# Gate products two steps ahead of use, uneven feed-forward tiles, layernorm squares between steps, and a shorter front

## The chip, the cores and the metric

The kernel runs on one core of a Trainium2 chip. The metric is the device time of one execution in microseconds. The engines are TensorE (PE), VectorE (DVE), ScalarE (ACT), GpSimd (POOL, here only an issuer of DMAs) and SyncE (SP, the issuer of most loads). Everything is fp32.

## The reference

The input x is (2, 1024, 1024): 2048 tokens of width 1024. It is layer-normalised, and two branches read the result.

```python
xn = layernorm(x)
# branch 1: a selective state space model
proj = xn @ W_in.T;  u, gate = proj[..., :2048], proj[..., 2048:]
u = silu(causal_conv4(u) + conv_b)
ts, Bm, Cm = split(u @ W_x.T, [64, 16, 16]), each rms-normalised
dt = softplus(ts @ W_dt.T + b_dt)
state = state * exp(dt * A) + (dt * u) * Bm      # scan over 1024 tokens, 2048 channels x 16 states
y = (sum_n state * Cm + u * D) * silu(gate);  s = y @ W_out.T
# branch 2: a feed-forward net 1024 -> 4096 -> 1024
g = silu(gelu(xn @ inter_w + inter_b) @ output_w + output_b)
out = x + s * g
```

## The kernel before

**Tiling.** Tokens are cut into four chunks of 512 (c = 0 to 3) and these into eight halves of 256 (h = 0 to 7, c = h // 2). Channels lie on partitions: 2048 channels are 16 tiles of 128. A half is worked through in eight steps (i = 0 to 7), each of which scans two channel tiles, called units U0 and U1.

**A unit on VectorE** (scan_first, scan_rest): dtu = dt * u (L847), twice a product of eight states with B (L823), four scans of four states (L832), twice the weighting with C (L840), the carry (L842), and the sums over states of the unit before (finish, L875 to L892), which ends in the gate's product. ScalarE makes the decays exp(dt * A) for each unit, 16 activations in four blocks, each block one scan ahead at most two buffers deep (decays, L548). GpSimd's DMAs add pairs of states (add_pair, L1041).

**Products on TensorE.** Beside the scan TensorE makes the large products, one weight tile (512 KB) at a time, streamed by SP into four buffers (weight, L282). A product is eight 128-row matmuls of 512 columns, each recorded as two. Kinds: "x" and "g" (the two halves of W_in, together "in" before), "ffn" (first layer into hid, second layer from hid), "late" (gates of chunk 0), and "out" (W_out, 256 columns, two products for one result). Four PSUM banks pm take them in turn. step_tiles(h, i) lists the tiles of a step; TensorE, SP and ScalarE follow this list, and that order is the whole schedule, there is no planner.

**Which step makes what.** An even half makes the next chunk's 16 x products (two a step), whose convolution VectorE makes in the same step and whose ssm products follow; an odd half makes the next chunk's 16 gate products and its 16 dt tiles (time steps). Each step also has four of the chunk's 64 feed-forward tiles. They come in four groups of 16: eight first-layer tiles, a gelu after each four, and eight second-layer tiles, which wait for both gelus (h_full) and are added up in DRAM through three stage buffers (partial_sum, store_partial). Out products of the half before are the last two of each step. In the last chunk (h6, h7) there is nothing of a next chunk.

**ScalarE's order in a step** (L734 to L807): carry and decays 0 and 1 of U0; evictions of the step before; carry, decays 2 and 3 of U0; evictions; dt tile 0; decays 0 and 1 of U1; evictions; decays 2 and 3 of U1; evictions, silus of convolution or gates, then dt tile 1 last. Every wait of ScalarE for a product holds up the decays behind it, and VectorE's sums for dt tile 1 (L946) are its last work of a step.

**Layernorm of chunk c + 2** lies in the odd half's steps 6 and 7: SP loads the chunk once the last first-layer tile of step 5 is done (L356, x_chunk), which holds up every load behind it in SP's queue; TensorE sums for the mean after the third tile of step 6; VectorE centres; ScalarE squares all eight tiles at the end of step 6 through two buffers, and TensorE sums the squares behind the first tile of step 7 (square_sum); the root is at the end of step 7, and VectorE normalises (L962, L964).

**The front** is the work before the first scan: layernorm of chunks 0 and 1, x products, convolution and ssm of chunk 0, then PRE_J = 4 rounds of two gate products and two time steps on VectorE and ScalarE (pre_dt). The other four rounds are made in h0, their gates as "late" products into p_out.

Of the kernel before, what the change touches and what calls it, by code (L numbers as in the profile page):

```python
# [37 lines left out]
PRE_J = 4  # L38
# [34 lines left out]
for h_ in range(NH):  # L73
    for i_ in range(NI):
        for kind_, k_ in step_tiles(h_, i_):
            W_NO[h_, i_, kind_, k_] = len(W_NO)
            if kind_ in ("in", "ffn"):
                M_NO[h_, i_, kind_, k_] = len(M_NO)
# [4 lines left out]


G_NO = {}
for h_ in range(NH):
    for i_ in range(NI):
        before_ = (h_, i_ - 1) if i_ > 0 else (h_ - 1, NI - 1)
        if before_[0] >= 0 and before_[1] % 4 >= 2:
            G_NO[(*before_, "ffn", 3)] = len(G_NO)  # L90
        if 0 < before_[0] < NH - 1:
            G_NO[(*before_, "out")] = len(G_NO)
        if i_ % 4 >= 2:
            for k_ in range(3):
                G_NO[h_, i_, "ffn", k_] = len(G_NO)
G_NO[NH - 1, NI - 1, "ffn", 3] = len(G_NO)
# [11 lines left out]
def dt_job(h, i):  # L108

    c = h // 2  # L110
    if c < NCH - 1 and h % 2 == 1 and i > 0:
        return c + 1, i - 1
    if c > 0 and h % 2 == 0 and i == 0:
        return c, NI - 1


def build(nc, xT, params, w_x, w_g, w_1, w_2, w_o, w_ssm, w_dt, outT):
# [7 lines left out]
    with ctx:  # L125
# [41 lines left out]
        yflat = yin[:, :, :, :].rearrange("p a d t -> p (a d t)").rearrange("p (d t) -> p d t", t=TC)  # L167
# [26 lines left out]
        pre_wssm_full, pre_chain, pre_exp, pre_ln = sem("pre_wssm_full"), sem("pre_chain"), sem("pre_exp"), sem("pre_ln")  # L194
        pre_stored, late_full, late_stored = sems("pre_stored", 2), sem("late_full"), sems("late_stored", 2)
# [48 lines left out]
        def ut_use(e, half, i):  # L244
            if e == 0:
                return half * NI + i
            return NI + PRE_J + (e - 1) * 2 * NI + half * NI + i

        def gate_no(e, ch):
            return ch if e == 0 else 2 * PRE_J + (e - 1) * DT + ch  # L250

        def pre_dt(j):

            b = j % 2 if j < PRE_J else 1
            return [yflat[:, 8 * b + 2 * n:8 * b + 2 * n + 2] for n in range(4)]

        def pre_buf(j):

            return (j % 2, j // 2) if j < PRE_J else (1, PRE_J // 2 + j - PRE_J)

        def late_before(h, i):
            if h == 0 and 0 < i <= PRE_J:
                return i - 1
# [14 lines left out]
        def _(sp):  # L278
# [18 lines left out]
            def scan_unit(U):  # L297
# [3 lines left out]
                if h % 2 == 0:  # L301
                    if c == 0 and j >= PRE_J:
                        sp.wait_ge(late_stored[k], 16 * (j - PRE_J + 1))
                    else:
                        sp.wait_ge(ut_stored[k], 16 * (ut_use(c, 1, j) + 1))
                    if c == 0:
                        buf, uses = pre_buf(j)
                        sp.wait_ge(pre_stored[buf], 32 * (uses + 1))
                    else:
                        sp.wait_ge(dt_stored, 16 * ((c - 1) * DT + ch + 1))  # L310
# [11 lines left out]
            for j in range(PRE_J):  # L322
                for k in range(2):
                    weight(("g", 2 * j + k), w_g[2 * j + k])
                dt_weights(0, j)
# [6 lines left out]
            for h in range(NH):  # L332
                c, half = h // 2, h % 2
                for i in range(NI):
                    s, G = i % 4, 2 * half + i // 4
# [861 lines left out]
```

## Time and profile before

| what | us |
|---|---|
| time, median of 3 runs | 3570.76 |
| lowest and highest | 3569.24, 3572.52 |
| the profiled execution: time | 3567.71 |
| the profiled execution: span from first to last instruction | 3565.9 |
| TensorE busy | 3334.5 |
| VectorE busy | 3185.0 |
| ScalarE busy | 1873.6 |

Busy time counts an instruction from its start to its end, so a pipelined TensorE can look full while instructions begin a little apart. The stretches used below begin where VectorE starts the first unit of a half or a step: h0 260.3, h1 688.0, h2 1134.8, h3 1532.1, h4 1979.6, h5 2377.5, h6 2778.9, h7 3145.3; the last scan's work ends about 3504.5, and the last products and stores follow.

### The profile page before, as it was taken

To read this page: it belongs to the slowest core of one execution; us is meant where nothing else is said; L and a number is where in the kernel's file an instruction comes from. 1 tells how busy PE (TensorE), PEld (TensorE's weight loads), DVE (VectorE), ACT (ScalarE), POOL (GpSimd) and SP (SyncE) were. 2 spreads that over 40 slices of the span, in tenths; PEclk is the share of its full clock that TensorE was granted. 3 is DMA by queue.
4 is the path that set the end of the run, shared out by engine and by line. 5 is a ranking of instruction groups with operands and counts; after the bars stand their busy time and mean duration, and the time that the engine had idled before them with its cause. 6 is when DMAs were issued, how large, how long until landed. Compare 5 with 4: busy or idle time off the path is not lost. (4 is left out here: it accounts for less than half of the span.)

```text
span 3565.9 us, 27890 instructions
## 1 busy us (share of the span) xinstructions
PE 3334.5 (94%) x8600; PEld 1634.9 (46%) x8600; DVE 3185.0 (89%) x2607; ACT 1873.6 (53%) x3635; POOL 442.8 (12%) x580
## 2 busy tenths in 40 slices
PE   8899999899999999999999999999999968787878
PEld 3344444344444455444444445444444534343436
DVE  3259999999969999999986999999999899999995
ACT  2155545476736544457764644547676544444441
POOL 0000101111101010111111101111211111111110
PEclk9999999999999999999999999999999989898989
DMA  3245555767767566687765756586867755676676
GB/s 127 99 159 155 158 157 143 208 176 188 193 169 208 157 179 168 164 229 191 193 192 151 204 162 177 153 226 183 202 174 205 202 151 151 151 208 159 168 181 182
DMA packets 239523, 624.26 MB, mean 175 GB/s; under 512 B 32400, under 2 KB 87696, under 8 KB 235280
## 3 DMA queue, kind: packets, MB, share of 16 engines
q0 software_dynamic: 68608, 212.11, 30.4%
q1 hardware_dynamic: 147152, 341.16, 28.8%
q10 hardware_dynamic: 23616, 69.22, 5.3%
q8 instruction: 69, 1.13, 0.1%
q14 instruction: 78, 0.64, 0.1%
HBM read 389.35 MB, written 105.12 MB: 139 GB/s over the span
## 5 line engine op out<-in xcount | busy, mean ns | idle before, releaser
L379 PE MATMUL pm<-xn,wts 128*128 128x512 f32 x3968 | 1748.6, 599 | 50.2 <-ACT hid L604 20.4
L379 PEld LDWEIGHTS pm<-xn,wts 128*128 128x128 f32 x3968 | 757.5, 192 | 1010.9 <-issue 979.4
L832 DVE TENSOR_TENSOR_SCAN work<-decay,work 128x1028 f32<-128x1028 f32 x512 | 1162.4, 2291 | 15.1 <-ACT decay L548 6.5
L379 PE MATMUL pm<-hid,wts 128*128 128x512 f32 x2048 | 905.5, 601 | 113.8 <-ACT hid L614 113.0
L548 ACT ACTIVATE decay<-unit,aneg 128x256 f32<-128x256 f32 x2048 | 858.4, 496 | 126.4 <-DVE work L832 123.6
L379 PEld LDWEIGHTS pm<-hid,wts 128*128 128x128 f32 x2048 | 392.7, 193 | 616.2 <-issue 498.9
L840 DVE TENSOR_TENSOR work<-work,cbc 128x2048 f32<-128x2048 f32 x256 | 587.0, 2293 | 37.4 <-DMA cbc<-bc_d 10.9
L823 DVE TENSOR_TENSOR work<-bbc,dtu 128x2048 f32<-128x2048 f32 x256 | 586.0, 2289 | 5.5 <-DMA work<-work 1.0
L1041 POOL DMA_DIRECT2D work<-work x255 | 222.7, 873 | 2636.1 <-DVE carry L842 2609.1
L379 PE MATMUL p_out<-yin,wts 128*128 128x256 f32 x1824 | 406.1, 381 | 6.6 <-issue 6.6
L379 PEld LDWEIGHTS p_out<-yin,wts 128*128 128x128 f32 x1824 | 348.3, 191 | 79.0 <-issue 34.0
L540 ACT ACTIVATE work<-carry 128x8 f32<-128x8 f32 x192 | 40.9, 213 | 601.6 <-DVE yin L887 282.7
L875 DVE TENSOR_TENSOR work<-work 128x1024 f32<-128x1024 f32 x128 | 153.6, 1200 | 0.0
L548 ACT ACT_TABLE_LOAD x115 | 147.5, 1283 | 0.7
L622 ACT ACTIVATE stage<-pm 128x512 f32<-128x512 f32 x128 | 72.3, 580 | 129.3 <-PE pm L379 124.8
L537 ACT ACTIVATE work<-zeros 128x8 f32<-128x8 f32 x64 | 13.7, 215 | 228.6 <-DVE yin L887 120.7
L907 DVE SCALAR_TENSOR_TENSOR ut<-xin,par,ut 128x512 f32<-128x512 f32 x192 | 129.9, 747 | 0.0
L904 DVE TENSOR_SCALAR ut<-xin,par 128x512 f32<-128x512 f32 x64 | 29.3, 484 | 97.2 <-ACT xin L571 92.6
L631 ACT ACTIVATE stage<-p_out 128x256 f32<-128x256 f32 x48 | 18.0, 374 | 170.3 <-DMA g_d<-stage 167.1
L1052 POOL DMA_DIRECT2D g_d<-stage x96 | 107.1, 1282 | 1.4 <-issue 1.4
L946 DVE SCALAR_TENSOR_TENSOR dtb<-dtb 128x512 f32<-128x512 f32 x48 | 33.0, 687 | 83.1 <-ACT dtb L652 83.0
L604 ACT ACTIVATE hid<-pm,par 128x512 f32<-128x512 f32 x128 | 81.6, 669 | 40.1 <-PE pm L379 40.0
(115 smaller groups left out, 1923.3 us busy)
## 6 DMA issues: line engine op xcount, KB each, us to landing
wts<-in_w SPq DMA_DIRECT2D x256, 512.0 KB, 4.5
work<-work POOLq DMA_DIRECT2D x255, 514.0 KB, 5.3
wts<-in_w_o SPq DMA_DIRECT2D x128, 512.0 KB, 3.9
unit<-spill SPq DMA_DIRECT2D x128, 384.0 KB, 4.4
wts<-in_w_x SPq DMA_DIRECT2D x64, 512.0 KB, 4.0
wts<-in_w_g SPq DMA_DIRECT2D x64, 512.0 KB, 4.1
g_d<-stage POOLq DMA_DIRECT2D x128, 256.0 KB, 7.5
spill<-ut ACTq DMA_DIRECT2D x120, 256.0 KB, 4.1
```

The source lines that it names most:

```text
L379: mm = pe.matmul(out, lhsT=wts[:, n % NW, k], rhs=rhs[:, k], start=start and k == 0, stop=stop and k == 7)
L540: act.activation(col0, carry[:, channel(U), pair_states(j)].unsqueeze(2), ACT.Copy)
L548: ins = act.activation(decay[:, block_no % 2, n, 1:], unit[:, U % NU, 0], ACT.Exp, scale=aneg[:, a:a + 1])
L604: act.activation(hid[:, 4 * s + k], pm[bank(key)][:, :], ACT.Identity, bias=col(C_B1, G * GRP + 4 * s + k))\
L622: act.activation(stage[:, n % NG], pm[bank(key)][:, :], ACT.Copy).then_inc(evacuated[bank(key)], 1)
L823: dve.tensor_tensor(pair_view(U, j, 1, TS + 1), bbc[:, pair_states(j), :], dtu[:, :].unsqueeze(1).to_broadcast([P, 2 * Q, TS]), ALU.mult). ...
L832: dve.tensor_tensor_scan(flat, decay[:, n % 2].rearrange("p n t -> p (n t)"), flat, 0.0, ALU.mult, ALU.add).then_inc(decay_free, 1)
L840: dve.tensor_tensor(pair_view(U, j, 0, TS), pair_view(U, j, 1, TS + 1), cbc[:, pair_states(j), :], ALU.mult)\
L875: dve.tensor_tensor(work[:, a, :, 0:TS], work[:, a, :, 0:TS], work[:, b, :, 0:TS], ALU.add).then_inc(folded, 1)
L907: ins = dve.scalar_tensor_tensor(out=ut[:, k], in0=xin[:, k, t:t + TC], scalar=w, in1=ut[:, k], op0=ALU.mult, op1=ALU.add)
L1041: pool.dma_start(work[:, to].rearrange("p n t -> p (n t)"), work[:, frm].rearrange("p n t -> p (n t)"), accum_op=ALU.add).then_inc(paired[ ...
L1052: pool.dma_start(g_d[m, :, toks(c)], stage[:, n % NG], accum_op=ALU.add).then_inc(staged_out[n % NG], 16)
```

## The change

- **Gates.** Of a chunk's 16 gate products, those of steps 2 to 7 are made in the chunk's own first (even) half in steps 0 to 5, two steps ahead of use; those of steps 0 and 1 in steps 6 and 7 of the odd half before (gate_job). Those in even halves go from PSUM through one silu into gx and to DRAM (gate_tile, gate_store); those in odd halves as before through ut.
- **Feed-forward tiles.** They are numbered 0 to 63 through a chunk. An even half takes [2]*6 + [4]*2 = 20 of them, an odd half [6]*6 + [4]*2 = 44; the last chunk four in each step. A gelu follows the eviction of each fourth first-layer tile.
- **Order in a step.** In odd halves, steps 0 to 5, the out products stand in the middle of the feed-forward tiles. evictions() assigns each tile one of four points of ScalarE's step, the fourth of them in the next step.
- **Stores.** GpSimd issues the stores of each point ahead of the pair add that stood before them (store_staged).
- **Layernorm squares.** Squares 0 and 1 are made at the end of step 6, the others at the first three points of step 7; TensorE's square sums follow the first four tiles of step 7, two each.
- **Front.** PRE_J = 2. Chunk 0's time steps are made by the same dt_tile as the others: four tiles in the front, two in each of h0's steps 0 to 5. Squares and square sums of chunk 1 stand ahead of the last convolution's silu and ssm products; gate product 0 stands between the ssm's close and its mean of squares. SP loads the dt weights of a round ahead of its gate weights.

```diff
+def ffn_tiles(h):
+    if h // 2 == NCH - 1:
+        return [4] * NI
+    return [2] * 6 + [4] * 2 if h % 2 == 0 else [6] * 6 + [4] * 2
+
 def step_tiles(h, i):
-    c, half, s = h // 2, h % 2, i % 4
-    ins, ffn = [("in", k) for k in range(2)], [("ffn", k) for k in range(4)]
-    if c == NCH - 1:
-        tiles = ffn
-    else:
-        tiles = ffn[:2] + ins + ffn[2:] if s == 0 else ins + ffn
-    if h == 0 and i < PRE_J:
-        tiles = tiles[:4] + [("late", 0)] + tiles[4:] + [("late", 1)]
-    return tiles + ([("out", 0), ("out", 1)] if h > 0 else [])
+    c, half = h // 2, h % 2
+    f0 = sum(ffn_tiles(h)[:i]) + half * sum(ffn_tiles(h - 1))
+    f = [("f", f0 + n) for n in range(ffn_tiles(h)[i])]
+    x, g = [("x", k) for k in range(2)], [("g", k) for k in range(2)]
+    out = [("out", k) for k in range(2)] if h > 0 else []
+    if c == NCH - 1:
+        return f[:3] + g + f[3:] + out if half == 0 and i < 6 else f + out
+    if half == 0:
+        if i == 0:
+            return g + x + f + out
+        return x + f[:1] + g + f[1:] + out if i < 6 else x + f + out
+    if i < 6:
+        n = {0: 4, 3: 2}.get(i, 3)
+        return f[:n] + out + f[n:]
+    return g + f + out
+
+def evictions(h, i):
+    points = {1: [], 2: [], 3: [], 4: []}
+    n = 0
+    for kind, k in step_tiles(h, i):
+        if (kind, k) == ("out", 0):
+            continue
+        point = [1, 2, 2, 3, 3, 4, 4, 4][n]
+        if h // 2 < NCH - 1:
+            if h % 2 == 1 and i == 3 and n == 1:
+                point = 1
+            if h % 2 == 0 and i == 0 and n == 3:
+                point = 2
+        points[point].append((h, i, kind, k))
+        n += 1
+    return points
+
+def gate_job(h, i):
+    c = h // 2
+    if h % 2 == 0 and i < 6:
+        return c, i + 2
+    if c < NCH - 1 and h % 2 == 1 and i >= 6:
+        return c + 1, i - 6
...
# SP, end of the odd half's step 5
-                        sp.wait_ge(product_done, done((h, i, "ffn", 3)))
+                        sp.wait_ge(product_done, max(done((h, i, kind, k)) for kind, k in step_tiles(h, i) if kind == "f"))
                         if c + 2 < NCH:
                             x_chunk(c + 2)
...
# TensorE, front
+            square_sum(1, p_st[1][:, :], [dtb[:, 0], dtb[:, 1]])
             ssm_products(0, NI - 1)
-            square_sum(1, p_st[1][:, :], [dtb[:, 0], dtb[:, 1]])
             ssm_close(0)
+            bank_product(("g", 0), xn[0])
             ssm_square_means(0)
...
# TensorE, layernorm
-                            if (i, n) == (7, 0):
-                                square_sum(c + 2, p_ssm[:, :], ln_sq)
+                            if i == 7 and n < 4:
+                                square_sum(c + 2, p_ssm[:, :], ln_sq, (2 * n, 2 * n + 1))
...
# ScalarE, front
             for i in range(PRE_J):
-                for k in range(2):
-                    gate_input(0, i, k, ("g", 2 * i + k))
-                gate_silu(0, i, [("g", 2 * i), ("g", 2 * i + 1)])
-                pre_dt_exp(i)
-                pre_dt_ln(i)
+                dt_tile(0, i, 0)
+                for k in range(2):
+                    gate_tile(0, i, k, ("g", 2 * i + k))
+                gate_store(0, i, [("g", 2 * i), ("g", 2 * i + 1)])
+                dt_tile(0, i, 1)
...
# ScalarE, end of a step
+                    if more and half == 0:
+                        conv_silu(c + 1, i)
+                    evict(h, i, 3)
+                    if half == 0 and (i > 0 or not more) and gate_job(h, i):
+                        gate_store(*gate_job(h, i), gate_keys)
+                    if half == 1 and gate_job(h, i):
+                        gate_silu(*gate_job(h, i), gate_keys)
```

## Rows read from the trace of the kernel before

**Rows 1.** The page's first part: busy us, share of the span, instructions.

```profile
PE 3334.5 (94%) x8600; PEld 1634.9 (46%) x8600; DVE 3185.0 (89%) x2607; ACT 1873.6 (53%) x3635; POOL 442.8 (12%) x580
```

**Rows 2.** Windows: front, h0, h1 to h5, h2, h3, h6; length, busy time by engine.

```profile
0.00:260.30 260.30, 234.54 (x519) 98.41 (x520) 100.27 (x123) 77.55 (x131) 4.66 (x12) 0.97 0.36 128
260.30:688.00 427.70, 421.42 (x973) 183.33 (x972) 412.86 (x349) 221.16 (x431) 41.73 (x54) 1.00 0.58 157
688.00:2778.90 2090.90, 2040.35 (x5310) 1000.90 (x5309) 1952.33 (x1589) 1235.99 (x2352) 290.12 (x381) 0.99 0.69 186
1134.80:1532.10 397.30, 392.97 (x1042) 196.70 (x1041) 389.54 (x328) 202.72 (x434) 42.40 (x55) 1.00 0.66 177
1532.10:1979.60 447.50, 432.95 (x1113) 208.77 (x1112) 396.77 (x319) 281.92 (x508) 74.37 (x99) 0.99 0.71 190
2778.90:3145.30 366.40, 303.14 (x809) 156.54 (x808) 351.30 (x263) 162.64 (x361) 43.59 (x57) 0.90 0.62 165
```

**Rows 3.** Windows of steps: h0's 0, 4; h1's 6; h2's 0, 6; h5's 4; h6's 0, 5.

```profile
260.30:306.10 45.80, 45.80 (x108) 20.32 (x107) 44.97 (x36) 23.85 (x55) 3.70 (x5) 1.00 0.56 156
481.50:540.70 59.20, 59.20 (x138) 25.75 (x137) 55.77 (x50) 35.09 (x67) 5.17 (x7) 1.00 0.58 165
984.30:1078.60 94.30, 88.30 (x228) 42.84 (x227) 52.45 (x47) 39.65 (x67) 7.87 (x10) 0.96 0.58 165
1134.80:1188.40 53.60, 53.60 (x141) 26.42 (x140) 52.14 (x48) 34.93 (x67) 5.50 (x7) 1.00 0.72 202
1433.90:1483.00 49.10, 49.10 (x132) 24.71 (x131) 48.20 (x43) 26.40 (x55) 4.89 (x6) 1.00 0.64 166
2575.70:2624.70 49.00, 49.00 (x127) 23.32 (x126) 47.96 (x41) 34.59 (x67) 8.65 (x13) 1.00 0.82 195
2778.90:2835.10 56.20, 53.85 (x142) 26.46 (x141) 47.39 (x39) 32.12 (x64) 6.71 (x9) 0.99 0.78 233
3012.40:3056.70 44.30, 23.89 (x64) 13.13 (x64) 43.40 (x33) 20.97 (x45) 4.02 (x5) 0.73 0.47 124
```

**Rows 4.** Timeline of PE (start, length, what, count, idle before): h1, h3, h5, h6.

```profile
996.64 9.37 PE L379 MATMUL pm<-xn,wts 128*128 128x512 f32 x16 [6.00 <-DMA wts<-in_w_g]
...
1810.44 1.12 PE L439 MATMUL p_st<-ssm,wdt 64*128 64x512 f32 x2
1811.49 14.00 PE L379 MATMUL pm<-xn,wts 128*128 128x512 f32 x32
1825.33 7.07 PE L379 MATMUL p_out<-yin,wts 128*128 128x256 f32 x32
1840.88 8.80 PE L379 MATMUL pm<-xn,wts 128*128 128x512 f32 x16 [8.48 <-DMA wts<-in_w_g]
...
2678.63 7.11 PE L379 MATMUL pm<-xn,wts 128*128 128x512 f32 x16 [1.06 <-DMA wts<-in_w_g]
...
2883.29 22.29 PE L379 MATMUL pm<-hid,wts 128*128 128x512 f32 x45 [27.64 <-ACT hid L614]
```

**Rows 5.** Timeline of DVE in the front: the second chunk is normalised.

```profile
196.49 4.43 DVE L964 TENSOR_TENSOR xn<-xn,dtb 128x4096 f32<-128x4096 f32 x1
```

**Rows 6.** Timeline of SP at the end of h1's step 5.

```profile
983.76 0.38 SPq L295 DMA_DIRECT2D xn<-in_xT  x1
...
986.69 1.34 SPq L282 DMA_DIRECT2D wts<-in_w_g  x2
```

**Rows 7.** Timeline of ACT at the end of h1's step 6.

```profile
1043.49 1.28 ACT L594 ACT_TABLE_LOAD   x1
...
1046.34 1.15 ACT L691 ACTIVATE xin<-xn 128x512 f32<-128x512 f32 x2 [0.40 <-ACT ut L594]
...
1070.71 0.67 ACT L645 ACTIVATE dtb<-p_st,par 128x512 f32<-128x512 f32 x1
```

**Rows 8.** Timeline of DVE at the end of h1's step 6.

```profile
1076.54 0.69 DVE L946 SCALAR_TENSOR_TENSOR dtb<-dtb 128x512 f32<-128x512 f32 x1 [31.26 <-ACT dtb L652]
```

More of the change, by code:

```diff
@@ L37 @@
 NG = 3
-PRE_J = 4
+PRE_J = 2
 C_CONVW = 0
@@ L87 @@
     for i_ in range(NI):
[L88 to L96, printed above, removed]
+        for point_ in range(4):
+            for key_ in leaving(h_, i_, point_):
+                if (key_[2] == "f" and key_[3] % 16 >= 8) or (key_[2] == "out" and key_[0] < NH - 1):
+                    G_NO[key_] = len(G_NO)
+assert not any(evictions(NH - 1, NI - 1)[4])
 def ssm_job(h, i):
@@ L242, in pair_states, with u_use, ut_gate_use, gx_gate_use @@
             return slice(j * 2 * Q, (j + 1) * 2 * Q)
[L244 to L263, printed above, removed]
+        def u_use(e, j):
+            return j if e == 0 else NI + (e - 1) * (NI + 2) + j
+        def ut_gate_use(e, j):
+            return NI + (e - 1) * (NI + 2) + NI + j
+        def gx_gate_use(e, j):
+            return j if e == 0 else NI + (e - 1) * (NI - 2) + j - 2
         def staged_before(h):
@@ new lines, in hidden_tile @@
+            def hidden_tile(key):
+                n = key[3] // 16 * GRP + key[3] % 8
+                act.wait_ge(product_done, done(key))
+                act.activation(hid[:, n % 8], pm[bank(key)][:, :], ACT.Identity, bias=col(C_B1, n)).then_inc(evacuated[bank(key)], 1)
+                if n % 4 == 3:
+                    four = hid[:, n % 8 - 3:n % 8 + 1]
+                    for row in range(4):
+                        other = F_KEY[key[0] // 2, key[3] - row]
+                        act.wait_ge(evacuated[bank(other)], turn(other) + 1)
+                    act.activation(four, four, ACT.Gelu_apprx_tanh).then_inc(h_full, 1)
@@ L628, in out_tile, with evict @@
                 else:
-                    n = G_NO[h, i, "out"]
+                    n = G_NO[key]
                     wait(act, staged_out[n % NG], 16 * (n // NG))
                     act.activation(stage[:, n % NG, 0:TS], p_out[:, 0:TS], ACT.Copy).then_inc(out_free, 1)
+            def evict(h, i, point):
+                for key in leaving(h, i, point):
+                    kind, k = key[2:]
+                    if kind == "x":
+                        conv_input(key[0] // 2 + 1, key[1], k, key)
+                    elif kind == "g" and h % 2 == 1:
+                        gate_copy(*gate_job(h, i), k, key)
+                    elif kind == "g":
+                        gate_tile(*gate_job(h, i), k, key)
+                    elif kind == "out":
+                        out_tile(key)
+                    elif k % 16 < 8:
+                        hidden_tile(key)
+                    else:
+                        partial_sum(key)
             def combine_silu(c, m):
@@ L725, in _ @@
                 for i in range(NI):
-                    s = i % 4
                     U0, U1 = unit_no(h, i, 0), unit_no(h, i, 1)
-                    late = late_before(h, i)
-                    prev = (h, i - 1) if i > 0 else (h - 1, NI - 1)
-                    def input_of_next(k):
-                        (conv_input if half == 0 else gate_input)(c + 1, i, k, (h, i, "in", k))
+                    ln_next = half == 1 and c + 2 < NCH
+                    gate_keys = [(h, i, "g", k) for k in range(2)]
                     carry_in(U0, 0)
@@ L794, in _ @@
                         ssm_root(c + 1)
-                    if late is not None:
-                        pre_dt_ln(PRE_J + late)
-                    if h == 0 and i < PRE_J:
-                        late_gate(i, 0)
-                    if half == 1 and c + 2 < NCH:
+                    if ln_next:
                         if i == NI - 2:
-                            ln_squares(c + 2, ln_sq)
+                            ln_squares(c + 2, ln_sq, (0, 1))
                         if i == NI - 1:
@@ L984, in _ @@
             for j in range(PRE_J):
[L985 to L987 removed]
+                for k in range(2):
+                    dt_tile(0, j, k)
             for h in range(NH):
@@ L1099, in _ @@
             for j in range(PRE_J):
-                store_pre_dt(j)
+                for k in range(2):
+                    store_dt(0, j, k)
             for h in range(NH):
```

324 lines of the change are left out of this document (113 added, 211 removed).

## The prediction

> **What bounds the kernel now.** I read the page's busy table first. TensorE is busy 94% and VectorE 89% of the span [rows 1]: two engines near full, so the question is which of them sets each stretch. The windows by half chunk answer it [rows 2]. In them h is a half of 256 tokens (h0 to h7), h even is the first half of a chunk, and a step is one of the eight passes over two channel tiles. The front (0 to 260.3) has VectorE at 100 of 260 us and TensorE at 235. From h0 to h5 both are nearly full. In h6, the last chunk, VectorE works 351.3 of 366.4 and TensorE only 303.1; h7 (359.2 long) is like it. The windows by step are sharper [rows 3]: a plain even step takes 49.1 us with VectorE at 48.2, a plain odd step 49.0 with 47.96, a step of the last chunk 44.3 with 43.4, a step of h0 that still makes time steps 59.2 with 55.8. About 1 us in a step is the room between instructions, so VectorE paces all of these. One step stands out: h1's step 6, with the layernorm, takes 94.3 us while VectorE works 52.5. h3 has the same (447.5 against h2's 397.3 [rows 2]).
>
> TensorE's own pace comes from the timeline [rows 4]. Two products start 13.84 us before what follows (1811.49 to 1825.33), so 6.9 each; an out pair is 6.9; a dt product 1.05. An odd step has six products, an out pair and two dt products: 6 x 6.9 + 6.9 + 2.1 = 50.4. VectorE needs 49.0. An even step has 41.4 + 6.9 + 1.7 (two ssm products, of the dt product's kind and at most its price) = 50.0 against 49.1. So TensorE is slower by 1 to 1.5 us a step and drifts behind; in the trace it is ahead in most of the middle only because the layernorm step has stopped VectorE for about 40 us twice. Its idle time in h1 to h5 is 2090.9 - 2040.3 = 50.6 us [rows 2]. That is the ceiling of what any edit there can give as long as its work stays the same: removing VectorE's 31 us stall does not remove TensorE's work under it.
>
> **The sum is made against the profiled execution:** 3567.7 us around a span of 3565.9. The median of the three runs is 3570.8, 3 us higher; I carry the difference over unchanged.
>
> **Part 1, the front (260.3 to about 236).** Four gate products go (4 x 6.9 = 27.6 of TensorE) and two of the four rounds of time steps. What is then last is ScalarE. The squares of the second chunk, moved ahead of the last convolution's silu, leave the ssm root where it is, since TensorE now puts gate product 0 between close and mean. So the second chunk is normalised at 196.49 + 4.43 = 200.9 as before [rows 5]. From there ScalarE runs in order: a dt tile (relu, abs, load, exp, add one, load, ln) is 5.8 us, from 1070.71 until VectorE starts on it at 1076.54 [rows 7, 8]; a pair of gates with its table load took from 1043.49 to 1046.34 plus one eviction of about 0.6, so about 3.4 [rows 7]. Four dt tiles and two gate pairs are 23.2 + 6.8 = 30.0, and once it waits 2.1 for VectorE's three instructions of 0.69 on the previous tile [rows 8]: 200.9 + 32.1 = 233.0. VectorE's last dt tile adds 2.1: 235. SP now holds g2's weights behind the dt weights, which wait for the first dt products; that is about 6 us of TensorE under ScalarE's chain, free. With one such thing surfacing I take 236, a gain of 24. Bounds: 260.3 - 27.6 = 233 if TensorE alone counts, 248 if both gate pairs wait for it.
>
> A row against a rule: each table load in the trace is 1.28 us, and the seven instructions of a dt tile fill its 5.8 us with nothing between them [rows 7, 8]. The Trainium skill ("ScalarE: Activation LUTs", What ACT_TABLE_LOAD costs) charges a drain of some 1.38 us on top of every load. By it the ten loads of this chain would cost 13.8 us more and the front would end near 250; this trace shows no such drain, so no rival stands for it.
>
> **Part 2, h0 (427.7 to about 415).** Its steps 1 to 4 made late time steps on VectorE (59.2 us a step, 55.8 busy [rows 3]); now steps 0 to 5 make two dt tiles each, 4.2 us over a plain even step. The step that already does this, h2's step 0, takes 53.6 [rows 3]. Step 0 has no earlier unit to finish and was 45.8 [rows 3]: now 50.1. Sum 50.1 + 5 x 53.3 + 2 x 49.1 = 415: 13 less. TensorE has 6 x 6.9 + 1.7 + 2.1 = 45.2 of work in a 53.3 us step. That is the cover; without it nothing here changes by more than 3.
>
> **Part 3, the middle, h1 to h5 (2090.9, about +8).** In h1 to h5 each half keeps its count of products: 12 gates become 12 feed-forward tiles in odd halves, and the other way round in even ones.
> - *Layernorm step 6.* The scalar engine does two squares (until 1047.5), then waits for TensorE's products and square sums and reaches the dt tile at 1070.7: 23.2 us [rows 7]; VectorE loses 31.3 there [rows 8]. With squares 2 to 7 in step 7 that wait goes. But SP loads the next chunk only after the last first-layer tile. It issued at 983.76, the first gate weights at 986.69, and TensorE started at 996.64: 12.9 us, of which the out pair covered 6.9 and 6.0 showed [rows 4, 6]. Now the last tile of step 5 is that feed-forward tile itself; nothing follows it, and the whole 12.9 shows. Before, the step was 12.3 us to that start and 82.0 from it to the next step (1078.6). After: about 5 + 12.9 = 18.0, and 82.0 - 23.2 = 58.8, together 76.8 instead of 94.3.
> - *Step 7.* TensorE enters it 1 us behind VectorE instead of 22 ahead. The root and the last dt tile then stand behind the fifth product on ScalarE: 1 + 5 x 6.9 + two dt products 2.1 + eight square sums 7.5 = 45.1, an eviction 0.6, the gates' silus 2.5, the root 2.0 (a load and an activation), the dt tile 5.8, its sums 2.1, normalising 7.8 (reciprocal 3.4 and 4.43 [rows 5]): 66 us. Before it was 56 (1078.6 to h2's start at 1134.8 [rows 2, 3]). The pair: 142.9 against 150.4, a gain of 7.5. In h3 the gap was 8.48 [rows 4], so 15.4 in full and a gain of 5.5.
> - *Odd steps 1 to 5.* With the layernorm stall shorter and a new wait in step 0 (feed-forward tile 24 needs tile 23 evicted at ScalarE's third point and the gelu, covered by one out pair alone), TensorE starts these steps level and VectorE goes at 50.4 instead of 49.0: +2 in h1, +6.5 in h3, +6.5 in h5.
> - *h5, step 6.* SP still waits for the feed-forward tile. Gap 1.06 before [rows 4], 1.06 + 6.9 = 8.0 now: +6.5.
> Sum -7.5 + 2 - 5.5 + 6.5 + 6.5 + 6.5 = +8.5. Bounds: -25 (half the ceiling of 50.6), +25 (the three bared out pairs 20.7 and the step 0 waits 3 x 3, less what the vanished idle at step 7 gives back).
>
> **Part 4, h6 (366.4 to about 379).** Twelve gate products arrive, two in each of steps 0 to 5. TensorE there has 6 x 6.9 + 6.9 = 48.3 against VectorE's 44.3 [rows 3]: 4 us a step over. Step 0 was 56.2 [rows 3], bound by late broadcasts, and stays. Step 2 starts with a second-layer product that waits for the gelu, as the one that ended TensorE's 27.64 us of idle at 2883.29, 3.8 into that step [rows 4]; from there 4 x 4.0 = 16 of lag builds up by step 6, plus 3.8, less the some 8 us by which TensorE may trail before ScalarE's decays are late. That is +12. Steps 6 and 7 have slack. Bounds +4 and +24 (all six steps at 48.3).
>
> **Part 5, costed at nothing.** Evictions at other points, stores ahead of the pair adds on POOL and gates in gx: each is under a step with 10 us or more of room on ScalarE (h5's plain step: 34.6 busy of 49.0 [rows 3]); a pair add delayed past its 10 us of room would cost VectorE what it overshoots, up to 5 us a step. h7 and the tail keep their work.
>
> Sum: -24 - 13 + 8 + 12 = -17. 3567.7 - 17 = 3550.7 for the profile, **3554 for the median**.
>
> **Rivals.**
> - *A. The layernorm stall is gone for good* (12%). If VectorE's 38 us twice come back in full, the middle falls by up to 50.6 and the time is 3571 - 24 - 13 - 45 + 9 = 3498; half of it, 3520. For it: the 31.3 us wait is the largest of VectorE. Against: TensorE's books above.
> - *B. TensorE pays for its new place, slower than before* (15%). The bared waits at step 6 (12.9, 15.4, 8.0) and the step 0 waits all fall on a TensorE that is already last, and six steps of h6 run at 48.3: +25 and +24 against -37 gives +12, 3583. It decides as soon as the middle and h6 together cost over 37. For it: the drift of 1 to 1.5 us a step; after a gap the first product took 8.80 instead of 7.0 [rows 4], some 2 us more each. Against: step 7 and the even halves start with TensorE less far ahead, so idle of 4 to 5 us there goes.
> - *C. Only the front counts* (18%): h0's gain is lost because ScalarE's order (convolution silu, gates, dt tile last) makes VectorE wait some 2 us in each of six steps: 3571 - 24 + 8 + 12 = 3567.
> - *My forecast* (55%), own range 3540 to 3566.
>
> The range takes in C, the near half of B and of A's smaller form: 3526 to 3582. A difference of 0.2% (7 us) is about what can be told from none. Faster by more (under 3563.6): 0.50 of my 0.55, all of A, a little of C: 0.65. Within it: the rest of C and a bit of B: 0.20. Slower: 0.15.
>
> **What would show it.** First VectorE unit at 233 to 248 (not before 233). h0 at 412 to 420. h1's and h3's step 6 at 75 to 80 and step 7 at 63 to 68, with a TensorE gap of 13 to 15 us before step 6's first gate product. Plain odd steps at 50.4, no longer 49.0. h6's steps 3 to 5 near 48. I am wrong if step 6 falls under 65 with step 7 at 56 (A), or if h6 takes 390 and the middle 2115 (B).

## The result and the profile after

| what | before | after |
|---|---|---|
| time, median of 4 runs, us | 3571.64 | 3524.73 (3520.96 to 3527.90) |
| ratio, with its 95% interval | | 0.9871 [0.9857, 0.9885] |
| the profiled execution: time, span, us | 3567.71, 3565.9 | 3527.90, 3526.1 |

The change makes the kernel faster by 47 us, nearly three times the 17 that I forecast; the time lies 1.3 us below my range. Timed once more in e5 below it was 41 us faster; the intervals of the two ratios overlap. The spans differ by 39.8 us, and the parts of that sum are below, between the starts of VectorE's first unit of each half as before.

| stretch | before | after | difference | predicted |
|---|---|---|---|---|
| front | 260.3 | 234.6 | -25.7 | -24 |
| h0 | 427.7 | 414.4 | -13.3 | -13 |
| h1 to h5 | 2090.9 | 2091.3 | +0.4 | +8 |
| h6 | 366.4 | 374.5 | +8.1 | +12 |
| h7, to its last unit | 340.7 | 340.5 | -0.2 | 0 |
| from the last unit to the end (tail) | 79.9 | 70.8 | -9.1 | 0 |

The page after, busy time, answers to [rows 1]. TensorE keeps its work, VectorE has 29 us less and ScalarE 28 more:

```profile
PE 3333.5 (95%) x8600; PEld 1635.3 (46%) x8600; DVE 3155.8 (89%) x2591; ACT 1901.2 (54%) x3668; POOL 444.6 (13%) x580
```

Windows of the kernel after: front, h0, h1 to h5, h6. The columns are those of [rows 2], whose rows they answer:

```profile
0.00:234.60 234.60, 208.20 (x455) 87.15 (x456) 77.43 (x103) 71.35 (x128) 3.08 (x9) 0.96 0.36 127
234.60:648.90 414.30, 378.28 (x840) 160.02 (x839) 406.06 (x352) 255.40 (x486) 39.08 (x52) 0.96 0.55 152
648.90:2740.20 2091.30, 2040.72 (x5317) 1004.06 (x5316) 1952.91 (x1590) 1217.40 (x2314) 295.66 (x386) 0.99 0.70 185
2740.20:3114.70 374.50, 372.82 (x998) 188.82 (x997) 351.39 (x263) 186.65 (x386) 47.14 (x61) 1.00 0.69 187
```

In h1 to h5 TensorE is idle 2091.3 - 2040.7 = 50.6 us, as much as before, but in other places. Before, it waited 15.5 us in all for gate weights at step 6, 16.5 for the means of the state-space products, 8.9 for the layernorm's root and 9.6 for other things; the waits after stand below. In h6 TensorE went from 303 busy to 373 of 374.5; it now sets that half.

Windows of steps after: h0's 4, h1's 6 and 7, h5's 2 and 4, h6's 5 (against [rows 3]):

```profile
444.90:498.10 53.20, 51.06 (x112) 21.84 (x113) 52.16 (x47) 35.88 (x65) 5.25 (x8) 0.94 0.55 150
949.90:1021.80 71.90, 61.71 (x152) 28.86 (x151) 52.45 (x47) 35.48 (x60) 7.20 (x9) 0.93 0.68 184
1021.80:1087.80 66.00, 66.00 (x173) 31.95 (x171) 55.28 (x41) 40.86 (x79) 10.67 (x14) 1.00 0.76 214
2425.80:2479.70 53.90, 53.90 (x141) 26.19 (x140) 48.06 (x40) 35.62 (x64) 8.97 (x13) 1.00 0.71 175
2577.30:2626.30 49.00, 49.00 (x129) 23.99 (x129) 47.96 (x40) 35.40 (x61) 7.22 (x10) 1.00 0.56 142
2972.90:3022.30 49.40, 49.40 (x133) 24.90 (x132) 43.41 (x34) 25.90 (x51) 4.06 (x5) 1.00 0.58 158
```

The steps of the odd halves, from the same starts (us), before and after:

| half | kernel | steps 0 to 7 |
|---|---|---|
| h1 | before | 49.4 48.4 50.9 50.6 48.6 48.4 94.3 56.1 |
| h1 | after | 50.9 48.4 51.5 52.9 48.4 48.8 71.9 66.0 |
| h3 | before | 51.5 49.0 49.0 49.0 49.0 49.1 94.1 56.8 |
| h3 | after | 50.7 49.0 52.9 50.9 49.0 49.0 75.2 66.3 |
| h5 | before | 51.1 49.0 49.0 49.0 49.0 49.0 54.7 50.6 |
| h5 | after | 50.3 50.9 53.9 50.9 49.0 49.0 61.0 50.6 |
| h6 | before | 56.2 44.3 44.3 44.3 44.3 44.3 44.3 44.3 |
| h6 | after | 54.0 44.3 44.7 44.3 45.4 49.4 48.1 44.3 |

What TensorE waited for in h1 to h5 of the kernel after (us in total, times, longest):

```profile
PE pm L418 <- DMA wts<-in_w_g: 28.6, 3, 12.4
PE p_ssm L470 <- ACT dtb L719: 15.4, 2, 13.7
PE pm L418 <- ACT hid L658: 6.6, 3, 3.2
```

The first row is the start of step 6 in h1, h3 and h5. The second is the mean of squares of the state-space products, which waits for ScalarE's squares; the third is second-layer products that wait for a gelu, at the start of odd halves. The timelines there, SP first, then TensorE (against [rows 6] and [rows 4]):

```profile
953.62 0.38 SPq L336 DMA_DIRECT2D xn<-in_xT  x1
954.04 1.45 SPq L333 DMA_DIRECT2D wdt<-in_w_dt  x2
955.54 1.14 SPq L323 DMA_DIRECT2D wts<-in_w_g  x2
```

```profile
939.69 13.90 PE L418 MATMUL pm<-xn,wts 128*128 128x512 f32 x32
963.78 8.74 PE L418 MATMUL pm<-xn,wts 128*128 128x512 f32 x16 [10.19 <-DMA wts<-in_w_g]
...
1800.90 10.01 PE L418 MATMUL pm<-xn,wts 128*128 128x512 f32 x16 [12.42 <-DMA wts<-in_w_g]
...
2636.85 10.17 PE L418 MATMUL pm<-xn,wts 128*128 128x512 f32 x16 [5.96 <-DMA wts<-in_w_g]
```

Windows of these three products (the columns of [rows 2]; the third last is TensorE's granted clock, as a share of 2.4 GHz):

```profile
963.80:972.50 8.70, 8.70 (x17) 3.61 (x17) 8.12 (x9) 0.00 (x0) 0.04 (x1) 0.81 0.78 235
1800.90:1810.90 10.00, 10.00 (x17) 4.07 (x17) 7.36 (x8) 0.00 (x0) 0.90 (x1) 0.71 0.80 247
2636.80:2647.00 10.20, 10.15 (x17) 4.14 (x17) 10.03 (x10) 2.75 (x7) 2.02 (x3) 0.69 0.82 259
```

SP issues the chunk when step 5's last feed-forward tile ends, and the first weights of step 6 behind it. In h5 there is no chunk to load, and its 5.96 us are behind the wait alone. TensorE has nothing to do until the weights land: the whole stretch shows, as the prediction said, with the out pair no longer over it. The product behind each gap then takes 8.7, 10.0 and 10.1 us to the start of the next in place of 6.9, at a mean granted clock of 0.81, 0.71 and 0.69: TensorE stood idle, and the product ran in part at the lower level of 1.2 GHz.

### The profile page after: what moved, and what is told of

Same layout as the page of the kernel before. It is cut to its first block and busy times, and to the rows that moved or that the text cites. A ratio compares the mean times of both kernels' runs of the same rounds, so it can differ in the third digit from the quotient of the medians.

```text
span 3526.1 us, 27993 instructions
## 1 busy us (share of the span) xinstructions
PE 3333.5 (95%) x8600; PEld 1635.3 (46%) x8600; DVE 3155.8 (89%) x2591; ACT 1901.2 (54%) x3668; POOL 444.6 (13%) x580
## 5 line engine op out<-in xcount | busy, mean ns | idle before, releaser
L418 PE MATMUL pm<-xn,wts 128*128 128x512 f32 x4096 | 1811.5, 601 | 78.3 <-DMA wts<-in_w_g 35.9
L418 PEld LDWEIGHTS pm<-xn,wts 128*128 128x128 f32 x4096 | 785.4, 193 | 1076.8 <-issue 1062.6
L927 DVE SCALAR_TENSOR_TENSOR dtb<-dtb 128x512 f32<-128x512 f32 x64 | 44.0, 687 | 108.5 <-ACT dtb L711 108.5
L1030 POOL DMA_DIRECT2D g_d<-stage x96 | 93.4, 1073 | 141.1 <-ACT stage L665 140.9
L892 DVE TENSOR_TENSOR work<-work 128x512 f32<-128x512 f32 x128 | 88.8, 694 | 4.4
```

What stands on the lines that cost most here:

```text
L418: mm = pe.matmul(out, lhsT=wts[:, n % NW, k], rhs=rhs[:, k], start=start and k == 0, stop=stop and k == 7)
L892: dve.tensor_tensor(work[:, a, 0:2, 0:TS], work[:, a, 0:2, 0:TS], work[:, a, 2:4, 0:TS], ALU.add).then_inc(folded, 1)
L1030: pool.dma_start(g_d[f % 8, :, toks(h0 // 2)], stage[:, n % NG], accum_op=ALU.add)\
```

## Experiments

Each run was timed in turns with the kernel before on the same chip; its median there was 3567.51 us for the first four, 3566.34 for the next four and 3567.34 for the last four. Times in the expectations of changed kernels are set against 3525 for the kernel after.

**The tail. e1: the kernel before, with the last step's evictions at the kernel after's earlier points.** GpSimd's stores of them move likewise (left out below).

```diff
+ if (h, i) == (NH - 1, NI - 1): partial_sum(h, i, 0)     # point 1
+ if (h, i) == (NH - 1, NI - 1): partial_sum(h, i, 1); partial_sum(h, i, 2)   # point 2
+ if (h, i) == (NH - 1, NI - 1): partial_sum(h, i, 3); out_tile(h, i)         # point 3
- partial_sum(NH - 1, NI - 1, 3); out_tile(NH - 1, NI - 1)                     # behind all steps
...
```

> The kernel before, with one thing of the change: in the very last step ScalarE evicts the four feed-forward tiles and the out tile at points 1, 2, 2, 3, 3 (GpSimd's stores likewise earlier), not the last two behind the combine's silu. Theory (tail): the last 16 products wait for that eviction; in the kernel before they start 18.5 us after the last unit's start, in the changed kernel 10.6. So 8 to 9 us less, 3563, ratio 0.9975. Rival (no link): the products wait for VectorE's last units as the profile names them, 0 us.

Measured 3560.98 us, ratio 0.9982 [0.9974, 0.9991]; in the profile the tail falls from 79.9 to 72.6, and the last products start 10.9 us behind the last unit's start, where they started 18.5 behind it.

**e2: the kernel after, with the late order.**

```diff
         point = [1, 2, 2, 3, 3, 4, 4, 4][n]
+        if (h, i) == (NH - 1, NI - 1):
+            point = [2, 3, 3, 4, 4][n]
...
```

> The changed kernel with the last step's evictions put back to points 2, 3, 3 and behind the combine's silu. Theory (tail): 8 to 9 us more than the changed kernel, 3533. Rival: no change, 3525, the 9 us of the tail come from something else (fewer stores in flight, a TensorE less idle before it).

Measured 3527.49, ratio 0.9887 [0.9874, 0.9901], tail 74.4 against 70.8. The 8 to 9 us that I expected did not come; the 3 us in the time can't be told from none, since the two intervals overlap, while the 3.6 in the tail are more than the 1.0 between two profiles of the kernel after (e5). The rows explain why it is not the whole. ScalarE at the end of the kernels before, after, and e2 (start, length, idle before):

```profile
3498.33 0.72 ACT L635 ACTIVATE gx<-gx,par 128x512 f32<-128x512 f32 x1
3503.65 0.60 ACT L622 ACTIVATE stage<-pm 128x512 f32<-128x512 f32 x1 [4.59 <-DMA g_d<-stage]
3504.14 0.38 ACT L627 ACTIVATE xn<-p_out 128x256 f32<-128x256 f32 x1
```

```profile
3464.89 0.57 ACT L665 ACTIVATE stage<-pm 128x512 f32<-128x512 f32 x1
3465.36 0.36 ACT L671 ACTIVATE xn<-p_out 128x256 f32<-128x256 f32 x1
3465.75 1.28 ACT L695 ACT_TABLE_LOAD   x1
```

```profile
3463.88 0.72 ACT L699 ACTIVATE gx<-gx,par 128x512 f32<-128x512 f32 x1
3464.51 0.58 ACT L669 ACTIVATE stage<-pm 128x512 f32<-128x512 f32 x1
```

And TensorE's last products, before and after:

```profile
3504.56 6.38 PE L379 MATMUL p_ssm<-yin,wts 128*128 128x256 f32 x16 [10.43 <-DVE yin L892]
```

```profile
3465.78 5.30 PE L418 MATMUL p_ssm<-yin,wts 128*128 128x256 f32 x16 [12.10 <-issue]
```

The last unit starts at 3486.1 before and at 3455.3 after, so the last products follow 18.5 us and 10.5 us behind it. They wait for ScalarE's last eviction: it ends at 3504.52 before and at 3465.72 after. (The profile puts the wait down to VectorE before, and to nothing that it shows after; e1, which moved the evictions and their stores alone, decides between these.) Before, that eviction stood behind the combine's silu and then waited 4.59 us for a store to free a staging buffer. e2 has the silu ahead of it again (12.8 us from its last unit to the last products) but not the store's wait. The order of the tail's evictions and stores is the cause of most of the 9 us: e1 gives 7.3 of them without the rest of the change.

**The layernorm pair. e3: the kernel before with the squares spread over step 7.**

```diff
-    if (i, n) == (7, 0): square_sum(c + 2, p_ssm[:, :], ln_sq)
+    if i == 7 and n < 4: square_sum(c + 2, p_ssm[:, :], ln_sq, (2 * n, 2 * n + 1))
-    ln_squares(c + 2, ln_sq)
+    ln_squares(c + 2, ln_sq, (0, 1))      # step 6; (2,3), (4,5), (6,7) at points of step 7
 ...
```

> The kernel before, with the layernorm squares 0 and 1 at the end of step 6 and the others at three points of step 7, square sums behind the first four tiles. Theory (TensorE's books): VectorE's 31 us waits go, but step 7 grows to 66, and TensorE, no longer ahead, makes plain odd steps of h3 and h5 50 to 51; 5 to 20 us less, 3561. Rival (the stall is VectorE's alone): two times 31 us less, 3509.

Measured 3539.02, ratio 0.9919 [0.9905, 0.9932]. h1's steps 6 and 7 take 70.9 and 66.1, h3's 71.2 and 66.2, and the later steps stay at 49.0. h1 to h5 shrinks by 27.6 to 2063.3. That is more than the 5 to 20 us of my theory and less than the rival's 62: step 7 grew as the theory said, the odd steps did not.

**e4: the kernel after with the squares together again** (e3's edit reversed).

> The changed kernel with all eight squares at the end of step 6 again and their sums behind the first tile of step 7. Theory (TensorE's books): 8 to 20 us more, 3538: steps 6 back at 95 but steps 7 at 56 and the odd steps of h3 and h5 at 49. Rival: two times 31 us more, 3587.

Measured 3557.23, ratio 0.9969 [0.9956, 0.9981]: 32 us given back, over the theory's 8 to 20 and under the rival's 62. h1's pair is 94.8 and 56.5, h3's 96.1 and 56.8. TensorE is 22 us ahead again at the start of step 7 of h1 and h3, and still h3's steps 1 to 3 are 51.5, 53.9 and 50.9 and h5's 53.9, 53.9 and 50.9. So the slow odd steps don't come from a TensorE left without a lead by the shorter pair, as I had it.

The other half of that reason, the new wait in step 0, is in the traces. TensorE in h5's step 0 of the kernel after, then of e4:

```profile
2362.16 22.56 PE L418 MATMUL pm<-hid,wts 128*128 128x512 f32 x48 [3.21 <-ACT hid L658]
```

```profile
2390.38 19.91 PE L418 MATMUL pm<-hid,wts 128*128 128x512 f32 x40 [6.62 <-ACT hid L658]
```

The table has TensorE's lead, from the start of a step's first product to the start of the step on VectorE, at step 1 of h1, h3 and h5 (us, minus is late). e3 has no such wait.

| kernel | h1 | h3 | h5 |
|---|---|---|---|
| e3 | 0.5 | 4.2 | 4.2 |
| after | -0.5 | 0.1 | -2.8 |
| e4 | -0.6 | -3.4 | -5.8 |

In h3 and h5 the steps 1 to 3 are the longer the later TensorE comes into step 1. In h1 they are 2.9 us longer than before with hardly a difference in lead, so the wait isn't the whole.

**e5: the kernel after once more**, for the spread.

> The changed kernel again, on the same chip as the next three, for its place beside them and for the 7 us between profile and median. Ratio 0.986 to 0.988.

Measured 3525.18, ratio 0.9885 [0.9870, 0.9900], 41 us under the kernel before in its turns where the first turns had 47. Between the two profiles h5 differs by 2.1 us and the tail by 1.0; every other half by 0.3 at most.

**The idle time at step 6. e6: the out pair last in step 5.**

```diff
-        n = {0: 4, 3: 2}.get(i, 3)
+        n = {0: 4, 3: 2, 5: 6}.get(i, 3)
```

> The changed kernel with the out products of odd halves' step 5 behind its last feed-forward tile, so that they cover the weights that SP holds behind that tile. Theory (bared gap): TensorE's gaps ahead of step 6 shrink from 10.2, 12.4 and 6.0 us by 6.9, 6.9 and 6.0; VectorE's waits in step 6 (18.4, 21.1, 11.7 us) shrink by about as much: 14 to 20 us less than the changed kernel. Rival (TensorE has slack, as the kernel before with its squares spread showed): 0 to 5 us less.

Measured 3513.03, ratio 0.9850 [0.9835, 0.9865]: 12 us less. The theory had 14 to 20, its rival 0 to 5. In the profiles h5 gains 7.0 and h3 4.2, h1 only 1.3, and h6 loses 2.1. TensorE in h1 of e6:

```profile
947.07 7.07 PE L418 MATMUL p_out<-yin,wts 128*128 128x256 f32 x32
961.78 3.75 PE L418 MATMUL pm<-xn,wts 128*128 128x512 f32 x4 [7.64 <-DMA wts<-in_w_g]
```

The gap is 7.64 in place of 10.19, though 7.07 us of products now cover it. From SP's issue of the chunk (947.26) to the first gate product are 14.5 us here, 10.2 in the kernel after and 12.9 before [rows 4, 6]: issued earlier, the weights took longer to come. Which transfers held them up was not traced.

**e7: h6 and h7 with other counts of tiles.**

```diff
-        return [4] * NI
+        return [3] * 6 + [5] * 2 if h % 2 == 0 else [5] * 3 + [4, 5] + [4] * 3
```

> The changed kernel with the last chunk's 64 feed-forward tiles at three a step in h6's steps 0 to 5, five in its steps 6 and 7 and four or five in h7's, so that the twelve late gates fit under VectorE. Theory (h6 bound by TensorE): steps 4 to 6 of h6 fall from 45.4, 49.4, 48.1 to 44.3: 8 to 10 us less. Rival (gates' own stores or their wait set the pace): no change.

Measured 3529.35, ratio 0.9899 [0.9883, 0.9916]: my expectation of a gain missed. h6 falls to 369.6, but h7 grows by 10 to 350.5, with 52.2 in its step 2. TensorE in h6's step 2 of e7:

```profile
2859.93 4.32 PE L418 MATMUL pm<-hid,wts 128*128 128x512 f32 x5 [23.64 <-ACT hid L658]
```

Tiles 7 and 8 of a group now fall into the same step, so the second-layer product waits for the gelu of the one just before it: in h6 and h7 TensorE waits 72.5 us for gelus in four places, against 45.7 in three in the kernel after. Counts can't be moved without regard to where the gelus fall.

**e8: e6 and e7 together.**

> Both of the two before together. Theory: the sum, 22 to 30 us less than the changed kernel, 3498. Rival (one bound behind the other): no more than the larger of the two.

Measured 3518.32, ratio 0.9864 [0.9849, 0.9879]: no better than e6 alone, whose interval it overlaps. Against e6 in the profiles h6 gains 5.4 us and h7, again 350.6, loses 9.7.

**e9: ScalarE's second dt tile of odd steps ahead of the third point's evictions.**

```diff
+    if dt_first: dt_tile(*dt_job(h, i), 1)
     if more and half == 0: conv_silu(c + 1, i)
     evict(h, i, 3)
```

> The kernel after, with ScalarE's second dt tile of steps 1 to 5 of the odd halves (and of steps 6 and 7 of half 5) moved ahead of the evictions of the third point, where it stood behind them. Theory: odd steps 2 and 3 take 51.5 to 53.9 us in place of 48.4 to 49.0 because a gelu or another eviction stands in ScalarE's queue ahead of that dt tile, for whose exponent VectorE then waits (2.98, 4.41, 3.75, 1.78, 1.70, 4.80, 1.78 us in halves 1, 3 and 5, 21.2 us in all). With the tile first, about half to two thirds of that goes: 6 to 14 us less than 3525, and steps 2 of the odd halves at 49 to 51. Rival: the odd steps are long because TensorE's products come late, so that the evictions themselves are late; then nothing is gained, or the later evictions hold banks longer and the step 6s grow: 3525 to 3532.

Measured 3523.50, ratio 0.9875 [0.9861, 0.9888]: no difference from the kernel after, as the rival said. Odd steps 2 fall to 48.4 and 49.0, and steps 3 rise to 56.0, 54.7 and 56.9. In the profile h5 is 8.3 us shorter by its step 6 and h6 5.5 longer by its steps 0 and 4. ScalarE and VectorE in h5's step 2 of the kernel after, where VectorE is held:

```profile
2465.37 0.69 ACT L652 ACTIVATE hid<-pm,par 128x512 f32<-128x512 f32 x1 [6.03 <-PE pm L418]
2466.08 1.28 ACT L658 ACT_TABLE_LOAD   x1
2467.37 1.91 ACT L658 ACTIVATE hid<-hid 128x2048 f32<-128x2048 f32 x1
...
2471.23 0.67 ACT L704 ACTIVATE dtb<-p_st,par 128x512 f32<-128x512 f32 x1
...
2477.05 0.69 DVE L927 SCALAR_TENSOR_TENSOR dtb<-dtb 128x512 f32<-128x512 f32 x1 [4.80 <-ACT dtb L711]
```

and ScalarE in h5's step 3 of e9:

```profile
2491.77 0.69 ACT L652 ACTIVATE hid<-pm,par 128x512 f32<-128x512 f32 x1 [7.43 <-PE pm L418]
2492.47 1.28 ACT L658 ACT_TABLE_LOAD   x1
2493.77 1.91 ACT L658 ACTIVATE hid<-hid 128x2048 f32<-128x2048 f32 x1
2495.59 0.67 ACT L704 ACTIVATE dtb<-p_st,par 128x512 f32<-128x512 f32 x1
```

ScalarE's queue is the place of the delay, but at its head stands an eviction that waits 6 to 7 us for TensorE's product, then the gelu, then the dt tile. Put the second dt tile of step 2 before them, and the first dt tile of step 3, which stands behind the next such row, takes the delay: VectorE waits 7.8 us for it. From the half's start to the end of step 3 it is 203.7, 203.5 and 206.0 us in h1, h3 and h5 of the kernel after and 203.6, 202.4 and 205.1 in e9. So the order of ScalarE's queue says in which step VectorE waits, and hardly how long in all. This fits the rival, that the products come late.

**e10: the chunk's transfer, and SP's wait, behind the first two weight transfers of step 6.**

```diff
     weight((h, i, kind, k), src)
+    if half == 1 and i == 6 and n == 1:
+        sp.wait_ge(product_done, max(done((h, 5, ...)) ...)); x_chunk(c + 2)
 ...
-    if half == 1 and i == 5:
-        sp.wait_ge(product_done, max(done((h, i, kind, k)) ...)); x_chunk(c + 2)
```

> The kernel after, with SP's wait for the last feed-forward product of step 5, and the transfer of the chunk behind it, moved behind the first two weight transfers of step 6 in the odd halves. Theory: TensorE's gaps at step 6 (10.19, 12.42 and 5.96 us in halves 1, 3 and 5) are nothing but that order: the first weights of step 6 are issued behind the wait and, in halves 1 and 3, land behind a transfer of 2 MB. With the weights first the three gaps are under 1 us, step 6 of half 5 falls from 61.0 to about 51, those of halves 1 and 3 by 4 to 7 us each, so 3525 less 15 to 23: 3502 to 3510. Rival: in halves 1 and 3 the end of step 6 is set by the chunk's own arrival (mean, centre), which the change makes 1 to 3 us later; then only half 5 gains: 3514 to 3518.

Measured 3492.73, ratio 0.9787 [0.9774, 0.9801]: 32 us less than the kernel after, for one moved line, and more than I expected. Its steps 6 and 7 of h1, and what TensorE waited for in h1 to h5:

```profile
949.50:1009.40 59.90, 59.90 (x152) 28.38 (x151) 52.30 (x48) 35.74 (x60) 7.18 (x9) 1.00 0.76 204
1009.40:1075.60 66.20, 66.20 (x172) 31.94 (x171) 55.26 (x42) 40.81 (x79) 10.64 (x14) 1.00 0.78 213
```

```profile
PE p_ssm L469 <- ACT dtb L718: 15.7, 2, 13.5
PE pm L417 <- ACT hid L657: 8.1, 3, 4.0
```

The row on the gate weights is gone. Step 6 is 59.9, 59.6 and 51.8 in h1, h3 and h5 in place of 71.9, 75.2 and 61.0. The gaps were 28.6 in all and the three steps lose 36.8. The products behind the gaps make up the rest: from start to next start they took 8.7, 10.0 and 10.1 us in place of 6.9, which is 8.0 more, and 28.6 + 8.0 = 36.6. In e10 the two products before this place in h1 and the two behind it follow each other without a gap at a granted clock of 1.00 (932.40 to 960.00), 6.9 each. h1 to h5 as a whole gives 33.5: the steps 0 to 2 of h3 and h5 are 3.3 us longer. In h5 the wait alone was moved, and its step 6 gives 9.2. SP issues the chunk at 953.23, as early as before the move (953.62), since the weights had been issued long before (from 932.63).

**e11: the front's second-chunk squares back behind the last convolution silu.**

```diff
-    square_sum(1, p_st[1][:, :], [dtb[:, 0], dtb[:, 1]])
     ssm_products(0, NI - 1)
+    square_sum(1, p_st[1][:, :], [dtb[:, 0], dtb[:, 1]])
```

> The kernel after, with the sums of squares of chunk 1 in the front put back behind the last state-space products and the squares behind the last silu of the convolution, as before had them; gate tiles and dt tiles of the front stay as in after. Theory: this order gives 4 to 6 us of the front's 25.7 us; the front comes to 239 to 241 us from 234.6 and the time to 3529 to 3531. Rival: VectorE's normalisation of chunk 1 is hidden beside the dt tiles and only the two dropped pairs of gate tiles shortened the front: 3524 to 3526.

Measured 3533.72, ratio 0.9903 [0.9890, 0.9917]: above the 3529 to 3531 that I expected. The front is 240.3 against 234.6. VectorE starts to normalise the second chunk at 195.09 in the kernel after and at 200.74 in e11:

```profile
195.09 4.43 DVE L945 TENSOR_TENSOR xn<-xn,dtb 128x4096 f32<-128x4096 f32 x1
```

```profile
200.74 4.42 DVE L945 TENSOR_TENSOR xn<-xn,dtb 128x4096 f32<-128x4096 f32 x1
```

The front's end moves by those 5.7 us one for one, and the spans of the two profiles differ by 5.1. The medians differ by 9.0, but by the ratios of e5 and e11 it is 6.4 us, with intervals that overlap.

**e12: e6, e9 and e10 together.**

> The kernel after with three edits: the output products last in step 5 of the odd halves (which alone measured 12 us less), the dt tile first (the first kernel of this call), and the chunk's transfer behind the first weights of step 6 (the second). The output products last and the chunk's order take the same gap away, so they do not add up. Theory: step 6 of halves 1 and 3 at 65 to 69 and of half 5 at 49 to 51, odd steps 2 and 3 at 49 to 51: 3525 less 22 to 32, so 3493 to 3503. Rival: ScalarE is the limit of these steps and takes back what the orders give: 3510 to 3514.

Measured 3489.27, ratio 0.9781 [0.9768, 0.9794], the fastest of the study. h1 to h5:

```profile
648.70:2699.30 2050.60, 2031.20 (x5298) 1000.81 (x5297) 1951.85 (x1590) 1204.15 (x2304) 295.23 (x386) 0.99 0.71 189
```

That is below the 3493 to 3503 that I expected. TensorE is idle 19.4 us there, and h5 takes 401.4, what it took before the change. Against e10 alone the step is 3.5 us, and the two intervals overlap: e10 is nearly all of it.

## Why the prediction was off

- **The front (236 forecast, 234.6) and h0 (415, 414.4) were right, by their own working.** The last dt tile of the front came at 232.50 on VectorE, ScalarE's row of dt tiles and gate pairs ahead of it: 5.8 us a tile, 8.7 with a gate pair, and once a wait of 3.95 for the dt product, the "one such thing" allowed for. The tables' drain of the Trainium skill ("ScalarE: Activation LUTs", What ACT_TABLE_LOAD costs), which by the forecast's estimate would have put the front near 250, is not there in the kernel after either: a dt tile with two loads runs from 208.22 to 214.03. The reason for an unmoved normalisation of the second chunk was nearly right: it begins 1.4 us earlier, at 195.09 for 196.49. ScalarE's wait for the mean grew from 1.19 us to 6.47, in e11 too, for the gate product now ahead of it; without the reordered squares the normalisation would have come 5.7 us later (e11). The order paid for that product.
- **"h7 and the tail keep their work" failed: 0 forecast, -9.1 measured.** The work was kept, but its order was not. This is the step of the forecast that failed most. Part 5 put "evictions at other points" at nothing because each step has 10 us of room on ScalarE. The last step has no next step to hide in, and there the eviction is on the path: 18.5 us from the last unit to the last products became 10.5. I had not looked at the timeline of the end; e1 confirms the cause, with 7.3 of the 9.1 us.
- **The layernorm pair: right mechanism, one term too large.** Step 6 was put at 18.0 + 58.8 = 76.8 and was 13.9 + 58.0 = 71.9; step 7 was put at 66 and was 66.0. The term that was off is the start: the wait for the gate weights was 10.2, not the 12.9 read from before, and 3.7 us of TensorE's lead stood ahead of it, not 5. The pair gives 12.5 us in h1 instead of 7.5, and in h3 9.4 instead of 5.5, with a gap of 12.42 for 15.4. These 8.9 us are the miss of the middle; its other terms off, +2.4 in the odd steps and some -1.6 elsewhere, nearly cancel. The time from the chunk's issue to the first gate product has no fixed length: 10.2, 12.9 and 14.5 us in three kernels.
- **h5's step 6: +6.5 forecast, +6.3 measured, in part by luck.** The gap was 5.96 us where the forecast had 8.0; the slow product behind it, which the forecast had only in Rival B, made up for it. In e5 the step grew by only 4.4.
- **"TensorE starts these steps level and VectorE goes at 50.4 instead of 49.0": the size came out, the cause only in part.** Steps 0 to 5 of h1, h3 and h5 cost +4.6, +4.9 and +7.9, 17.4 against my 15. But the plain ones stay at 49.0, and steps 1 to 3 take the whole. e3, with the same shorter pair and the tiles as before, has none of it; e4, with the long pair and the rest of the change, has all of it. So it isn't the shorter pair. The new wait in step 0, the other reason given, is real: 3.2 us in h5, 6.6 in e4. But a TensorE that is late doesn't slow VectorE by itself: in e3 it drifts from 4.2 us ahead at step 1 to 2.1 behind at step 5, 1.6 a step where the forecast had 1.4, and these steps stay at 49.0. How much comes from the wait and how much from the uneven order of tiles, which puts an eviction and a gelu ahead of a dt tile, no run separates; e9 shows only that the dt tile's place in the queue isn't it. The cause stays open there.
- **The sum for h1 to h5 was too high (+8, measured +0.4), and its lower bound rested on a wrong reading.** I took half the ceiling of 50.6 us as the most that could be had, since TensorE is slower than VectorE in plain steps. e3 gives 27.6 and e12 gives 40.3 (2090.9 - 2050.6). TensorE makes up its lag in the layernorm pair: in e10 it is 1.1 us late at h1's step 7 and 6.7 ahead at h2's start. In e10's two rows it is full for 126 us and VectorE works 108. The ceiling itself held: e12, the shortest, still has 19.4 us of idle.
- **h6: +12 forecast, +8.1 measured, mechanism right.** TensorE is full (372.8 of 374.5). The late steps are 4, 5 and 6 (45.4, 49.4, 48.1), not 3 to 5, so the lag surfaces a step later than I counted. The steps 1 to 7 give +10.4 of the +12, and step 0, which was to stay, gives -2.2. The 8 us by which TensorE may trail, a term of that sum, has no row behind it. e7 shows that more than the number of tiles counts there.
- **The 3 us between profile and median did not carry over.** The profiled execution was 3.9 us under before's final median and 3.2 over after's. I had carried +3, so some 6 us of the miss are this, within the spread of single runs (all runs of the kernel before lie between 3563 and 3575 us); it takes the time past the end of the range. The profile's own difference would have given 3571 - 40 = 3531, inside it.
- **Rival A** (the stall gone for good, 12%) is what the measured time is nearest to. Its smaller form (3520) is within 5 us (the range was said to take it in, but begins at 3526). Yet step 6 at 71.9 isn't under 65 with step 7 at 56, the sign that I had set for it. Its gain is in the kernel: 27.6 by e3. The change spends 28 of it: against e3, the steps 6 of h1, h3 and h5 are 11 us longer and their steps 0 to 5 18. e10 gets back more than the first of these, since e3 still holds the weights behind the wait. **Rival B** put the price of the bared waits at a loss; the price of the waits was real (33 us by e10, the part that was there before included), but the pair paid for it. Its mark, a slower first product behind a gap, was right. **Rival C** is out: h0 kept its 13.

In one sum: predicted -17 and measured -39.8 in the profile. The 22.8 between them are 1.7 front, 0.3 h0, 7.6 middle, 3.9 h6, 0.2 h7 and 9.1 tail. The other 6.5 of the 29.3 us by which the median missed are +3 carried against -3.2 measured, and rounding.

## What to carry to other kernels

Read the timeline of the last step as closely as that of the longest stall: an order that costs nothing in the middle is on the path where nothing follows. Where a queue's order holds a wait for a compute engine, ask what is behind it: here two weight transfers behind one wait, three times, cost 33 us, and moving the wait past them was worth more than two thirds of the whole change. And a stretch where one engine is full for long after a stall is where it catches up, so being slower in plain steps doesn't by itself take a removed stall back.

## What the runs showed that I had not expected

- The time from SP's issue of a 2 MB chunk to the first product on the weights behind it was 10.2, 12.9 and 14.5 us in h1 of three kernels (after, before, e6). What else moved at these moments differs; the cause was not traced.
- A gap cost more than its length: 36.8 us of steps for 28.6 us of gaps. Behind gaps of 10.2, 12.4 and 6.0 us the first product ran at a mean granted clock of 0.81, 0.71 and 0.69 and took 1.8, 3.0 and 3.2 us more than 6.9; the shortest gap did not have the cheapest product. In e10, without the gap, the granted clock of h1's step 6 was 1.00, where the kernel after had 0.93.
- Two edits that each remove part of one wait do not add: e6 gave 12 us in the kernel after, e9 1, and both together on top of e10 3.5.
